# Residual chain with paged attention on one core: block addresses loaded nine at a time, x3 transposed back, VectorE preparation rewritten

**Profiler page.** The page is one execution under the profiler, slowest core; times in us unless marked ns, Lnnn a source line. Parts: engine busy times, 40 slices in busy tenths (PEclk is TensorE's granted clock), DMA queues, the critical chain, the costliest instruction groups (busy, mean ns, idle before and its releaser), DMA issues.

```text
span 124.6 us, 3167 instructions
## 1 busy us (share of the span) xinstructions
PE 110.9 (89%) x924; PEld 82.9 (67%) x924; DVE 91.2 (73%) x262; ACT 83.4 (67%) x291; POOL 70.6 (57%) x72
## 2 busy tenths in 40 slices
PE   6999999979999990398799899999999999999971
PEld 3354667769988860276687687778776886877550
DVE  6398999899899994013467889778898786665751
ACT  4008332967888893283989869788697897997520
POOL 8448788877877304878778787787887710000000
PEclk9999999999999999756999999999999999999999
DMA  3997795533443391213121212121402120010102
GB/s 67 417 401 261 216 173 194 135 110 107 126 123 108 97 314 48 59 38 96 37 73 47 62 31 67 33 73 28 129 9 90 30 63 3 0 50 0 42 0 84
DMA packets 11056, 12.58 MB, mean 101 GB/s; under 512 B 5491, under 2 KB 8828, under 8 KB 10912
## 3 DMA queue, kind: packets, MB, share of 16 engines
q0 software_dynamic: 3168, 5.13, 14.8%
q1 hardware_dynamic: 7440, 5.16, 14.2%
q10 hardware_dynamic: 432, 2.11, 4.3%
HBM read 13.55 MB, written 2.49 MB: 129 GB/s over the span
## 4 chain that ended last, share of the span: by engine, by line
PE 47%; SPq 19%; issue 11%; ACT 10%; DMA 7%; DVE 3%; POOL 1%; ACTq 0%; POOLq 0%
PE bank L994 11%; SPq L340 7%; SPq L332 7%; PE bank L833 6%; PE bank L1050 5%; PE bank L992 5%; PE bank L977 4%; PE bank L1033 4%; PE bank L1018 3%; PE bank L1010 2%; PE bank L973 2%; DMA new_rows<-qkv 2%; DMA w_rows<-early 2%; ACT early L486 2%; ACT spare L411 2%
## 5 line engine op out<-in xcount | busy, mean ns | idle before, releaser
L387 POOL DMA_INDIRECT hist<-new_rows,patch_idx x32 | 32.5, 1015 | 9.7 <-issue 9.7
L486 ACT ACTIVATE early<-bank,negmax 128x160 f32<-128x160 f32 x64 | 24.7, 391 | 10.3 <-DVE negmax L748 9.8
L373 POOL DMA_INDIRECT hist<-cache,hist_idx x24 | 25.4, 1057 | 8.3 <-issue 7.0
L748 DVE TENSOR_REDUCE negmax<-bank 128x2 f32<-128x320 f32 x32 | 15.7, 489 | 15.5 <-PE bank L994 13.3
L994 PE MATMUL bank<-early,qbd 128*128 128x160 f32 x128 | 24.3, 315 | 0.0
L994 PEld LDWEIGHTS bank<-early,qbd 128*128 128x128 f32 x128 | 20.9, 205 | 0.7
L476 ACT COPY early<-bank 128x384 f32<-128x384 f32 (+2 forms) x36 | 15.8, 443 | 4.8 <-PE bank L973 4.4
L380 POOL DMA_INDIRECT qkv<-new_rows,patch_idx x8 | 7.7, 957 | 8.8 <-DMA new_rows<-qkv 6.7
L486 ACT ACTIVATION_READ_ACCUMULATOR early<-bank,negmax 128x1 f32 x64 | 12.6, 197 | 0.0
L977 PE MATMUL bank<-cst,early 128*128 128x128 f32 x64 | 12.3, 273 | 0.0
L992 PE MATMUL bank<-bad,sel_sb 128*128 128x320 bf16 x32 | 10.3, 321 | 2.0 <-ACT early L476 1.2
(11 more groups left out here) (150 smaller groups left out, 218.8 us busy)
## 6 DMA issues: line engine op xcount, KB each, us to landing
early<-xT ACTq DMA_DIRECT2D x1, 1024.0 KB, 7.7
hist<-cache SPq DMA_DIRECT2D x64, 16.0 KB, 1.6
new_rows<-qkv SPq DMA_DIRECT2D x4, 256.0 KB, 2.6
out<-junk SPq DMA_DIRECT2D x8, 128.0 KB, 1.7
low_sb<-low SPq DMA_DIRECT2D x2, 320.0 KB, 7.7
cst<-const ACTq DMA_DIRECT2D x1, 526.0 KB, 4.6
Wqkv_sb<-WqkvT ACTq DMA_DIRECT2D x1, 512.0 KB, 3.4
hist<-new_rows,patch_idx POOLq DMA_INDIRECT x32, 2.5
```

The source lines that it names most:

```text
L373: nc.gpsimd.indirect_dma_start(hist[:, b, :], None, cache, bass.IndirectOffsetOnAxis(ap=hist_idx[:, b:b + 1].bitcast(U32), axis=0)).then_i ...
L387: nc.gpsimd.indirect_dma_start(hist[:, b, :], None, new_rows[0:rows], bass.IndirectOffsetOnAxis(ap=patch_idx[:, b:b + 1].bitcast(U32), axi ...
L486: nc.scalar.activation(Pr[:, n % 8, h, :], S_ps[n % 2][:, h, :], ACT.Exp, bias=negmax[:, n % 4, h:h + 1], accum_out=esum[:, g % 2, HH * j ...
L748: nc.vector.tensor_reduce(negmax[:, n % 4, :], S_ps[n % 2], AX_X, ALU.max, negate=True).then_inc(v_max, 1)
```

**Starting point.**

- Time, median of 3: 125.6 us
- Time of the profiled execution: 126.35 us
- Its span in the trace: 124.6 us
- PE busy: 110.9 us (89%)
- VectorE busy: 91.2 us (73%)
- ScalarE busy: 83.4 us (67%)
- GpSimd busy: 70.6 us (57%)
- Chain that ended last: PE 47%, SyncE's DMA issues 19%, issue 11%, ScalarE 10%, DMA 7%, VectorE 3%

**Task.**

```python
x = x + lora(x)            # W_base plus an adapter chosen per batch row
x = x + x @ W1[subject]    # per-batch 32x32 matrix mixing the tokens
x = x + x @ W2[condition]  # the same, another table
# attention, B=32 batches of T=32 tokens, 8 query heads, 4 key heads of 32, window 128
pos  = kv_lens[:, None] + arange(T)
q, k = rope(rms(x @ Wq.T), pos), rope(rms(x @ Wk.T), pos);  v = x @ Wv.T
k_blocks = k_blocks.at[block_tables[pos // 16], :, pos % 16].set(k)   # v_blocks likewise
scores = (q . k_all) * SCALE, kept where pos - 128 < kpos <= pos
x = x + softmax(scores) @ v_all @ Wo.T
```

**Patch.** SyncE now loads nine block addresses of a batch in one load, from a row `starts` that one small matmul and two VectorE operations make. Two more batches (22 and 23) come by blocks, two instead of three are issued ahead of the stores, and the stores are five parts (tiles 0-1, 2-3, 4-5, 6, 7). Results 0 and 1 are issued between later blocks.

x3 in row layout was a matmul of x1 by M for each tile, among the query projections, copied by ScalarE. It is now two transposes of x3T for each tile, the first four around the start of the loop and the others in its first four steps; ScalarE copies two tiles, VectorE six. The rotation of query tiles 2 and 3 moves into the first four steps of the loop. The angles are kept once instead of twice, and ScalarE makes the cosine from minus their absolute value by a bias. Most of the mask comes from eight ScalarE activations, and the selection matrix is loaded from DRAM. A maximum over 32 columns is halved twice before it is reduced. The two half-head additions of a rotation are one. The base products use four pairs of PSUM banks instead of two, and the second `low` load waits for xT.

```diff
-EARLY = 24
+K_PARTS = (slice(0, 2), slice(2, 4), slice(4, 6), slice(6, 7), slice(7, 8))
+EARLY = 22
+FETCHED_AHEAD = 2
+RESULT_BEHIND = (28, 30)
@@ SyncE @@
+            sp.wait_ge(s_x, 16)
             sp.dma_start(low_sb[:, LOW_A:], low[:, LOW_A:]).then_inc(s_lowB, 16)
...
+            sp.dma_start(sel_ints[:], sel).then_inc(s_sel, 16)
...
-                for j in range(BACK):
-                    r = BLOCK - 1 if j == 0 else 0
-                    row = base_row(regs[j], hist_idx[BLOCK * j + r:BLOCK * j + r + 1, b:b + 1], r)
+                sp.load(regs, starts[0:1, b - EARLY, 0:BACK + 1])
+                rows = [sp.snap(reg, min_val=0, max_val=CACHE_ROWS - BLOCK) for reg in regs]
+                for j in range(BACK):
                     sp.dma_start(hist[BLOCK * j:BLOCK * j + BLOCK, b, :],
-                                 cache[bass.DynSlice(row, BLOCK), :]).then_inc(s_hist[b], 16)
+                                 cache[bass.DynSlice(rows[j], BLOCK), :]).then_inc(s_hist[b], 16)
...
-            for b in range(EARLY, EARLY + 3):
+            for b in range(EARLY, EARLY + FETCHED_AHEAD):
                 blocks(b)
-            for j in range(TILES // 2):
-                store(j)
+            for part in range(len(K_PARTS)):
+                store(part)
...
+            for b in range(EARLY + FETCHED_AHEAD, B):
+                blocks(b)
+                if b in RESULT_BEHIND:
+                    result(RESULT_BEHIND.index(b))
@@ ScalarE @@
-                nc.scalar.activation(ahead[:, i, :], cv("ring"), ACT.Identity, bias=shifted[:, i:i + 1]).then_inc(a_ahead, 1)
+                nc.scalar.activation(ends[:, i, :], cv("ends"), ACT.Identity, bias=shifted[:, i:i + 1]).then_inc(a_ahead, 1)
+            act.wait_ge(v_shift, 2)
+            for i in range(TILES):
+                nc.scalar.activation(bad[:, i, BLOCK:WINDOW], cv("ring")[:, BLOCK:], ACT.Relu, scale=-1.0,
+                                     bias=still_bad[:, i:i + 1]).then_inc(a_bad, 1)
...
-                act.wait_ge(p_x3, j + 1)
-                nc.scalar.copy(x1[:, j, :], x3_ps[j % 2]).then_inc(a_x3, 1)
@@ VectorE @@
-            link(nc.vector.tensor_reduce(best[:], rows_best[:], AX_X, ALU.max))
+            for half in (B // 2, B // 4):
+                link(nc.vector.tensor_tensor(rows_best[:, :, :, 0:half], rows_best[:, :, :, 0:half],
+                                             rows_best[:, :, :, half:2 * half], ALU.max))
+            link(nc.vector.tensor_reduce(best[:], rows_best[:, :, :, 0:B // 4], AX_X, ALU.max))
...
-                        nc.vector.tensor_tensor(n[:, :, :, 0:HALF], s_[:, :, :, 0:HALF], c_[:, :, :, HALF:HD], ALU.add)
-                        last = nc.vector.tensor_tensor(n[:, :, :, HALF:HD], s_[:, :, :, HALF:HD], c_[:, :, :, 0:HALF], ALU.add)
+                        last = nc.vector.tensor_tensor(free(n, (HD, many * heads), (HALF, 2), (1, HALF)),
+                                                       free(s_, (HD, many * heads), (HALF, 2), (1, HALF)),
+                                                       free(c_[:, :, :, HALF:], (HD, many * heads), (-HALF, 2), (1, HALF)), ALU.add)
...
             q_sums(1)
-            rotate(0, HH * G, 1, range(3))
             q_sums(2)
-            rotate(0, HH * G, 1, (3,)).then_inc(v_q, 1)
...
+                if n + 4 < TILES:
+                    x3_out(n + 4)
                 j, at = n // 8 + 1, n % 8
-                if 2 <= j < TILES // 2 and at < 4:
+                if j < TILES // 2 and at < 4:
@@ TensorE @@
-                nc.tensor.matmul(x3_ps[i % 2], M_sb[:, i, :], x1[:, i, :], start=True, stop=True).then_inc(p_x3, 1)
+                for c in range(C):
+                    last = nc.tensor.transpose(x3_ps[i % 2][:, P * c:P * c + P], x3T[:, i, c, :], cv("ident"))
+                last.then_inc(p_x3, 1)
```

More of the change, by code:

```diff
@@ L58 @@
 KEYS = WINDOW + T
+ENDS = BLOCK + T
 STEP_W = HH * WINDOW + WINDOW
@@ L75 @@
 _at = 0
-for _name, _n in (("ident", P), ("slot", SLOTS), ("target", 3), ("t", 1), ("inv", HALF), ("same", P),
+for _name, _n in (("ident", P), ("slot", SLOTS), ("target", 3), ("t", 1), ("inv", HALF),
                   ("adapter", 1), ("order", RUNS * B), ("in_block", 2 * BLOCK),
-                  ("ring", KEYS), ("masked", BT), ("group", P), ("t_eye", T), ("behind", 1),
+                  ("ring", WINDOW), ("ends", ENDS), ("group", P), ("t_eye", T), ("behind", 1),
                   ("q_scale", HD), ("k_scale", HD), ("scaling", 1)):
@@ L113, in constants @@
     put("in_block", np.arange(2 * BLOCK)[None] % BLOCK - BIAS)
-    put("ring", np.concatenate([np.arange(WINDOW), np.arange(T)])[None])
-    put("masked", np.where(p[:, None] // T == np.arange(BT)[None], MASKED, 0.0))
+    put("ring", np.arange(WINDOW)[None])
+    put("ends", np.concatenate([np.arange(BLOCK), np.arange(T)])[None])
     put("group", p[:, None] // HD == p[None] // HD)
@@ L119, in constants, with selections @@
     return c
+def selections():
+    p, m = np.arange(P)[:, None, None], np.arange(P)[None, None]
+    j = np.arange(BT)[None, :, None]
+    rows = np.where((p % T == m % T) & (p // T == j), np.float32(MASKED), np.float32(0.0)).astype(np.float32)
+    return (rows.view(np.uint32) >> 16).astype(np.uint16).reshape(P, BT * P).view(np.int32)
 def free(ap, *dims):
@@ L128, in dram, with cond_resid_kernel @@
     return bass.AP(tensor=ap.tensor, offset=ap.offset, ap=[list(d) for d in dims])
-def cond_resid_kernel(nc, ints, const, low, xT, WbT, W1T, W2, WqkvT, WoT, cache,
+def cond_resid_kernel(nc, ints, const, low, xT, WbT, W1T, W2, WqkvT, WoT, cache, sel,
                       new_rows, w1_rows, w2_rows, out):
@@ L153, in cond_resid_kernel @@
         Wo_sb = sb("Wo_sb", [P, HH, D])
-        sel_sb = sb("sel_sb", [P, BT, P], BF16)
+        sel_ints = sb("sel_ints", [P, BT * P // 2], I32)
+        sel_sb = sel_ints[:].bitcast(BF16).rearrange("p (j m) -> p j m", j=BT)
         bad = sb("bad", [P, TILES, KEYS], BF16)
         spare = sb("spare", [P, TILES * KEYS])
-        ahead = spare[:].bitcast(I32).rearrange("p (i k) -> p i k", i=TILES)
+        ends = spare[:, 0:TILES * ENDS].rearrange("p (i k) -> p i k", i=TILES)
+        wrapped = spare[:, TILES * ENDS:TILES * (ENDS + 2 * BLOCK)].rearrange("p (m i k) -> p m i k", m=2, k=BLOCK)
         last_bad = sb("last_bad", [P, TILES])
+        still_bad = sb("still_bad", [P, TILES])
         shifted = sb("shifted", [P, TILES])
@@ L185, in cond_resid_kernel @@
         own_f = sb("own_f", [B, T])
-        own_t = sb("own_t", [T, B])
+        own_i = sb("own_i", [B, T], I32)
+        own_t = sb("own_t", [T, B], I32)
+        rows_i = sb("rows_i", [P, 2 * BLOCK], I32)
         nobody = sb("nobody", [P, 2 * BLOCK])
         unless = sb("unless", [P, 2 * BLOCK])
-        current = sb("current", [1, BLOCKWISE], I32)
+        starts = sb("starts", [1, BLOCKWISE, 12], I32)
+        look_back = sb("look_back", [P, 2, P])
         rows_f = sb("rows_f", [P, 2 * BLOCK])
@@ L195, in cond_resid_kernel @@
         pos = sb("pos", [P, TILES])
-        ang = sb("ang", [P, TILES, 2, HALF])
-        turns = sb("turns", [P, TILES, 2, HALF])
+        ang = sb("ang", [P, TILES, HALF])
+        turns = sb("turns", [P, TILES, HALF])
+        size = sb("size", [P, TILES, HALF])
+        quarter = sb("quarter", [P, 1])
         cossin = sb("cossin", [P, TILES, 2, HALF])
@@ L254, in cond_resid_kernel @@
         s_w1g, s_w2g, s_w1d, s_w2d, s_w1o, s_w2o = map(sem, ("s_w1g", "s_w2g", "s_w1d", "s_w2d", "s_w1o", "s_w2o"))
-        s_new = sem("s_new")
+        s_new, s_sel = sem("s_new"), sem("s_sel")
         s_hist = [sem(f"s_hist{b}") for b in range(B)]
-        s_behind = sem("s_behind")
         s_own = [sem(f"s_own{g}") for g in range(TILES)]
-        s_patch = [sem(f"s_patch{b}") for b in range(B)]
+        s_patch = s_hist[0:EARLY] + [sem(f"s_patch{b}") for b in range(EARLY, B)]
         s_out = [sem(f"s_out{g}") for g in range(2)]
@@ L284, in cond_resid_kernel @@
         z_ps = bank[3]
-        x1_ps = [bank[i][:, 0:D] for i in (4, 5, 6, 7)]
+        x1_ps = [[bank[i][:, 0:D] for i in two] for two in ((4, 5), (6, 7), (2, 3), (4, 5))]
         M_ps = bank[1][:, 0:TILES * T].rearrange("p (i c) -> p i c", c=T)
-        x3T_ps = [bank[3][:, 0:D].rearrange("p (c n) -> p c n", c=C), bank[4][:, 0:D].rearrange("p (c n) -> p c n", c=C)]
-        x3_ps = [bank[3][:, 0:D], bank[4][:, 0:D]]
+        x3T_ps = [bank[i][:, 0:D].rearrange("p (c n) -> p c n", c=C) for i in (3, 2)]
+        x3_ps = [bank[5][:, 0:D], bank[6][:, 0:D]]
         kv_ps = [bank[i][:, 0:2 * KW] for i in (5, 6, 7)]
@@ L329, in _, with store @@
[L329 to L333, removed]
+            def store(part):
+                tiles = K_PARTS[part]
+                sp.wait_ge(v_k, part + 1)
+                sp.wait_ge(a_kv, tiles.stop)
+                sp.dma_start(new_tiles[:, tiles, :], qkv[:, tiles, QW:]).then_inc(s_new, 16)
+            regs = [sp.alloc_register(f"row{k}") for k in range(BACK + 1)]
@@ L342, in blocks @@
```

(143 more changed lines are left out.)

88 lines of the change are left out of this document (36 added, 52 removed).

**Outcome.** The kernel now needs 4.6% less time.

The changed kernel takes 119.98 us (median of four executions, 119.78 to 120.24) against 125.88 us. The ratio is 0.9537, with a 95% interval of 0.9494 to 0.958.

A forecast was written before the change was run, and what follows sets the result against it. The prediction took the loop's start to be bound by new-row stores held back in SyncE's list, and the later loop by TensorE: 125.6 - 6.3 (earlier first scores) - 1.5 (clock) + 0.8 (added loop work) = 118.6 us, range 116.3 to 121.0.

The forecast's parts named there:

- The stores wait behind three batches of blocks: Before the loop: SyncE works on three batches' blocks from 17.57 to 42.80 us and only then issues the four stores.
- 4 to 4.5 us a batch with one load: SyncE's blocks: with one load for nine addresses, two batches end near 29 to 30 us and no store waits.
- The patches begin at 41.4: GpSimd before the loop: free near 38.9 us, it begins patches at 41.4 instead of 48.2, 6.8 us earlier.
- The last key tile is bound by ScalarE's copy and squares: Key rotation before the last store: lighter VectorE work gains less than 1 us, so the tile ends about 38 us.
- The projections would be in the way, so x3 leaving them counts: TensorE before the loop: without eight x3 matmuls of about 0.44 us each, projections end near 42.6 us, not 46.05.
- The low clock at the loop's start mostly vanishes, for another 1.5 us: Loop start: TensorE's gap shrinks, so the granted clock of 0.80 over 16 us mostly recovers, gaining 1.5 us.
- 0.8 us for copies and rotation quarters between the maxima: Four steps of the loop: added transposes, a copy and a quarter rotation each sit between score maxima, costing 0.8 us.
- The wait for the per-batch matrices behind ScalarE's eight mask activations stalls the first stage: First stage: with VectorE work delaying every early maximum, the loop gives the gain back, 125.5 us; within 1% had 0.04.
- the first scores came 6.9 us earlier, not 6.3: Loop start: with earlier patches and shorter projections, the first scores were to come some 6.3 us earlier.

**Why the prediction was right, and where its terms were not.**

The main cause of the outcome is that SyncE no longer holds back the stores of the new rows, so that GpSimd's patches begin at 41.15 us instead of 48.17. That is 7.0 us, and the traced span is shorter by 6.8. With SyncE's part of the change alone (two batches of blocks instead of three ahead of the stores, nine addresses in one load, 22 gathers instead of 24, two results between later blocks) the kernel took 120.88 us, against 126.0 for the kernel before in the same series. With only that part undone it took 126.67.

Which edit of that part does it was not isolated. In the kernel before, the second batch of blocks ended at 34.4, and the last key rotation at 38.85; so the estimate from its trace is that issuing the stores after two batches would have freed them even with single loads. In the changed kernel GpSimd waits 4.8 us for the stores after its 22nd gather, so two more gathers, 2.5 us, would not have delayed the patches either.

- **"The stores wait behind three batches of blocks": right.** SyncE's issues were 19% of the chain that ended last and are 0% of it now.
- **"4 to 4.5 us a batch with one load": too low.** It measured 6.4 for the first batch and 5.7 to 6.5 later, from 8.4. It cost nothing, since two batches ended at 31.3, and the last key rotation at 38.45.
- **"The patches begin at 41.4": right to 0.3 us.** They began at 41.15; the last key rotation ended at 38.45 (predicted about 38) and the last transfer at 40.4 (predicted 41.3).
- **"The last key tile is bound by ScalarE's copy and squares": not so at its end.** ScalarE's part was over at 34.77, and from there to 38.45 the chain is VectorE's rotations. With the keys rotated and stored in four pairs instead of five parts the last one ended 0.8 us earlier in the traces.
- **"The projections would be in the way, so x3 leaving them counts": partly.** They ended at 41.7 (predicted 42.6). With SyncE's part alone they ended at 46.4 and the first scores came 3.4 us later than in the changed kernel, but the patches kept running, and at the scores of batch 4 the lag was 1.65 us. With x3 and the rotation of query tiles 2 and 3 put back the kernel took 121.31 us against 119.98, of intervals that overlap. In that trace VectorE's rotation, up to 47.7, stood in the chain, and not TensorE's projections, which ended at 46.5; so the share of x3 alone is open.
- **"The low clock at the loop's start mostly vanishes, for another 1.5 us": the step that failed.** The clock did stay up, 1.00 where it had been 0.80 over 16 us. But the first four steps of the loop took 8.5 us after and 8.8 before. In the kernel before TensorE at the low clock did stand in the chain there, but GpSimd's patches came right behind it: one each 1.3 us and a reload after four, with 2.5 us from issue to landing. TensorE waited for patches 0.5 us of the four steps before and 2.8 after. With four of those patches left out of the changed kernel the steps took 6.95 us and the kernel 118.5. With extra matmuls in TensorE's gap of the kernel before, the granted clock of the four steps rose from 0.67 to 0.81 and they still took 8.8 us; the ratio of that kernel was 0.9952, some 0.6 us, and its interval (0.9907 to 0.9998) leaves out 1.5.
- **"0.8 us for copies and rotation quarters between the maxima": not seen.** They lie under the patch pace. With the four patches out the chain runs over them, yet the steps took 6.95 us with them, and 6.81 in the kernel with SyncE's part alone, which has none of them.
- **"The wait for the per-batch matrices behind ScalarE's eight mask activations stalls the first stage", the way to no gain: small.** The activations take 2.2 us of the chain and the store of the matrices is issued 1.0 us later, but TensorE idled 0.18 us for them.

The prediction was 118.6 us, 1.4 below the measurement. In the trace the first scores came 6.9 us earlier, not 6.3, and the loop gave neither the 1.5 back nor cost the 0.8. These three misses partly cancel, which is luck. The traced execution of the kernel before took 126.35 us, above its median of 125.88, and that of the changed kernel 119.78, below its median of 119.98, so the 6.8 us of the two spans overstates the 5.9 us of the medians.

The other VectorE work (mask, angles, halved maximum, joined addition) has no clear share. With all of it but not SyncE's part the kernel was no faster than before. Next to SyncE's part alone, the whole change starts the patches 1.5 us earlier and takes 0.9 us less; how much of that is VectorE's was not isolated. Storing the keys in pairs again took 120.59 us, too scattered (119.86 to 121.33) to say that the five parts help.

**What to carry to other kernels.**

When an issuing engine works a list in order, look for the entry that everything waits for and see what stands ahead of it; here 25 us of early fetches stood before four stores. By the estimate above, issuing them one batch sooner would have been enough here, before anything on the list was made faster. Then find the chain that comes next before adding up gains: in six of the eight kernels traced the span was the first patch's issue plus 76.2 to 77.2 us, whatever their clock. The two others were the one with x3 and the rotation back, whose loop began late at a low clock (78.4), and the one with fewer patches (75.0). A low clock in a stretch costs no more than TensorE's lead over the next hold, even where TensorE stands in the chain; here the patches were that hold, and close behind.

**What the hardware showed that was not expected.**

One load of nine addresses is cheap per address but not free. A block took SyncE 0.81 us with its own load and 0.48 without one, so a load cost about 0.33 us. The single load of nine took 0.75 us, and with what goes with it added about 1.2 us per batch (45.92 less 44.74, where the copy before it ended), 0.13 for each address. The page on DMA of the Trainium skill (DMA: Bandwidth & Descriptors, section "Latency and other measured facts") states a floor of about 600 ns for such a load. The trace of the kernel before is below it: of its 72 loads of one address from SBUF, 64 have a median of 0.27 us and the other eight one of 0.47.

The granted clock fell near 55 us in the kernel with the filled gap, after waits of 1.07 and 0.55 us, and stayed at 1.00 in the changed kernel after waits of 0.99, 0.46 and 0.91 us with TensorE busy 6.13 of 8 us ahead of them (38 to 46). Four executions of the changed kernel do not agree either: one of them shows 0.983 over its span, at 120.08 us in the midst of the others. What tells them apart stays open.
